# Second-half layer norm, transposes and gates placed behind the first half's gate sums, maxima and scores

### What is the reference?

```python
q = layernorm(x); k = v = ctx
ig = concat([q, k, v]) @ Wi + bi
fg = concat([q, k, v]) @ Wf + bf
F = cumsum(log_sigmoid(fg))              # over the 64 tokens
log_D[s, t] = F[s] - F[t] + ig[t]        # t <= s, else -inf
m[s] = max_t log_D[s, t]
D = exp(log_D - m)
C = (q_h @ k_h.T) / sqrt(16) * D         # per head
n = max(abs(C.sum(-1)), exp(-m))
h = (C / (n + eps)) @ v_h                # then a norm per head
x = x + h
# then: x + w3(silu(w1(ln(x))) * w2(ln(x))), 8-bit activations, ternary weights
```

### What was edited?

On VectorE, `layer_norm(1)` moves from ahead of `forget_sums(0)` to behind `split_maximum(0)`. On ScalarE, `make_kbd(0)` and `lay_maximum(0)` move ahead of the two evacuations of the second half's qT. On TensorE, `transpose_q(2)`, `transpose_q(3)` and `gates_of_q(1)` move behind `scores(0)`, in the place of six warming matmuls, and the nine warming matmuls ahead of `lay_maximum(0)` become twelve.

```diff
@@ ScalarE
             inverse_deviation(1)
             log_forget(0)
             lay_heads(0)
+            make_kbd(0)
+            lay_maximum(0)
             evacuate_qT(2)
             evacuate_qT(3)
-            make_kbd(0)
-            lay_maximum(0)
             weight_sum(0)
             log_forget(1)
             weight_sum(1)
@@ VectorE
             token_statistics(0)
             layer_norm(0)
             token_statistics(1)
-            layer_norm(1)
...
             forget_sums(0)
             running_maximum(0)
             split_maximum(0)
+            layer_norm(1)
             mean_of_v(0)
             first_heads_v(0)
             forget_sums(1)
@@ TensorE
             gates_of_ctx(0)
             gates_of_q(0)
             gates_of_ctx(1)
-            transpose_q(2)
-            transpose_q(3)
-            keep_warm(9, 6)
+            keep_warm(12, 6)
...
             lay_maximum(0)
-            gates_of_q(1)
             pe.wait_ge(s["kbd0_ready"], KG)
             scores(0)
-            keep_warm(6, 6)
+            transpose_q(2)
+            transpose_q(3)
+            gates_of_q(1)
             mask_decay(0)
             mask_decay(1)
```

### What did one profiled run look like?

The page is one execution under the profiler, slowest core; times in us unless marked ns, Lnnn a source line. Parts: engine busy times, 40 slices in busy tenths (PEclk is TensorE's granted clock), DMA queues, the critical chain, the costliest instruction groups (busy, mean ns, idle before and its releaser), DMA issues.

```text
span 97.3 us, 3094 instructions
## 1 busy us (share of the span) xinstructions
PE 83.1 (85%) x1215; PEld 48.8 (50%) x1215; DVE 75.3 (77%) x184; ACT 66.7 (69%) x126; POOL 69.7 (72%) x127
## 2 busy tenths in 40 slices
PE   5999997999999999999873999679069999998650
PEld 1334973733866956865741334234055555455430
DVE  1067799999398776589699989998993999999650
ACT  0312697995986888897596876949915688899500
POOL 7950007998999999887998996822578177986850
PEclk9999999999999999999995569999966999999999
DMA  2899994159921000000000000050140055276304
GB/s 15 260 383 344 411 398 162 53 109 400 357 65 24 0 3 7 10 0 7 0 7 0 0 0 0 0 108 0 25 86 0 7 108 104 65 175 141 108 0 162
DMA packets 12978, 9.97 MB, mean 103 GB/s; under 512 B 7821, under 2 KB 11661, under 8 KB 12965
## 3 DMA queue, kind: packets, MB, share of 16 engines
q1 hardware_dynamic: 12352, 9.37, 31.6%
q10 hardware_dynamic: 612, 0.42, 2.2%
HBM read 6.97 MB, written 1.25 MB: 84 GB/s over the span
## 4 chain that ended last, share of the span: by engine, by line
POOL 37%; DVE 32%; issue 11%; ACT 7%; DMA 5%; PE 4%; POOLq 1%; DVEq 0%; ACTq 0%
POOL vbd L340 6%; DMA xs<-x 5%; DVE fs L1017 4%; DVE kbd L1043 4%; POOL hq L472 3%; DVE st L777 3%; POOL w1f L380 3%; POOL w2f L380 3%; POOL hw L401 3%; DVE q L788 3%; POOL w2f L389 3%; POOL w1f L389 3%; POOL vbd L349 2%; POOL fs L463 2%; POOL C L479 2%
## 5 line engine op out<-in xcount | busy, mean ns | idle before, releaser
L1073 PE MATMUL bank<-warm 128*128 128x512 bf16 x63 | 17.9, 439 | 1.3 <-DVE warm L771 1.2
L977 DVE TENSOR_TENSOR C<-wide,D 128x512 f32<-128x512 f32 x16 | 10.3, 685 | 4.2 <-PE wide L1129 3.9
L1073 PEld LDWEIGHTS bank<-warm 128*128 128x128 bf16 x63 | 6.8, 112 | 10.7 <-issue 5.0
L703 ACT ACTIVATE sil<-wide,ts 128x1024 f32<-128x1024 f32 x8 | 8.9, 1108 | 4.6 <-PE wide L1273 2.5
L1043 DVE TENSOR_TENSOR kbd<-wide,sil 128x1024 f32<-128x1024 f32 x8 | 9.8, 1224 | 2.1 <-PE wide L1273 1.7
L636 ACT ACTIVATE D<-wide 128x512 f32<-128x512 f32 x16 | 9.3, 592 | 2.4 <-PE wide L1150 2.1
L472 POOL TENSOR_SCALAR hq<-kbd,fs 128x1024 f16<-128x1024 f32 x6 | 6.7, 1118 | 5.7 <-DVE fs L1020 5.4
L1273 PE MATMUL wide<-w1q,xqT 128*128 128x512 bf16 x32 | 9.1, 410 | 1.4 <-DVE xqT L942 0.7
L1192 PE MATMUL bank<-vbd,C 128*64 128x34 f32 x256 | 9.2, 226 | 1.0 <-DVE C L977 1.0
L1017 DVE TENSOR_REDUCE fs<-kbd 128x1 f32<-128x1024 f32 x8 | 9.8, 1220 | 0.3
L1273 PE MATMUL wide<-w2q,xqT 128*128 128x512 bf16 x32 | 9.7, 431 | 0.0
(11 more groups left out here) (149 smaller groups left out, 186.5 us busy)
## 6 DMA issues: line engine op xcount, KB each, us to landing
xs<-x SPq DMA_DIRECT2D x2, 512.0 KB, 6.3
kT<-ctxT SPq DMA_DIRECT2D x2, 512.0 KB, 7.5
vs<-vpair SPq DMA_DIRECT2D x2, 512.0 KB, 8.8
w1f<-w1T SPq DMA_DIRECT2D x1, 1024.0 KB, 11.7
w2f<-w2T SPq DMA_DIRECT2D x1, 1024.0 KB, 4.9
w3f<-w3T SPq DMA_DIRECT2D x1, 1024.0 KB, 7.9
out<-C SPq DMA_DIRECT2D x8, 128.0 KB, 1.8
gd<-gparts SPq DMA_DIRECT2D x2, 96.0 KB, 3.2
```

The costliest lines, as they stand in the source:

```text
L703: a.activation(sil[:, i % 2, :], wide[0][:, :], ACT.Silu, scale=ts[:, 7, i:i + 1]).then_inc(s["sil_ready"], 1)
L977: v.tensor_tensor(C[:, c % 2, :], bank[2 + c % 2][:, :], D[:, c % 3, :], ALU.mult).then_inc(s["C_ready"], 1)
L1073: mm(bank[b][:, :], warm[:, 0:P], warm[:, :], start=True, stop=True)
```

### What were the times without the change?

| | |
|---|---|
| median of 3 runs | 99.29 us (99.21 to 100.29) |
| profiled execution | 99.08 us, span 97.3 us |
| TensorE (matmuls) busy | 83.1 us, 85% |
| VectorE busy | 75.3 us, 77% |
| GpSimd busy | 69.7 us, 72% |
| ScalarE busy | 66.7 us, 69% |
| shares of the chain that ended last | GpSimd 37%, VectorE 32%, issue 11%, ScalarE 7%, DMA 5%, TensorE 4% |
| granted TensorE clock, mean | 0.947 |

### What was predicted before the run?

GpSimd's waits from the second half's gate split to the head norm, beside the chunk loop, were taken to bound the opening. GpSimd's split 0.9 us later, unrecovered, gave +0.9 us: 100.2 us, range 99.2 to 101.3 us.

### Did it help?

The edit cost 1.5% of the run time.

| | before | changed |
|---|---|---|
| median | 99.35 us (98.81 to 100.29, 6 runs) | 100.69 us (100.31 to 101.69, 6 runs) |
| ratio | | 1.0152, 95% interval 1.0085 to 1.0218 |
| profiled execution | 99.08 us, span 97.3 us | 101.25 us, span 99.5 us |
| granted TensorE clock, mean | 0.947 | 0.927 |
| chain, share of the span | GpSimd 37%, VectorE 32%, TensorE 4% | GpSimd 28%, VectorE 24%, TensorE 25% |

The change makes the kernel slower by 1.34 us. The profiled execution of the changed kernel is one of its longer ones, 2.2 us over that of before; the trace splits this into two parts.

A forecast was written before the change was run, and what follows sets the result against it.

The forecast's parts named there:

- Slower, by 0.9 us, to 100.2 us: Whole kernel: GpSimd's split of the second half starts 0.9 us later, with no idle time behind it to recover this.
- The layer norm hid in the wait for ScalarE, so moving it wins 0.6 us and not 1.4: VectorE, opening: gate sums also need ScalarE's logarithm, ending at 13.18 us, so their scan starts near 13.2 instead of 13.80.
- The layer norm takes 1.38 us in its new place too: VectorE, opening: the moved second layer norm, 1.38 us, follows the maxima at 16.0 us and ends near 17.4 us.
- The second half's gates are late and gm comes near 22.5 us: TensorE, opening: gates end near 20.5 us instead of 17.93; gate value near 22.5 us, GpSimd's split 0.7 to 1.1 us later.
- The chunk loop slips by 0.85 us because the first decay is late: Chunk loop: first decay near 23.4 us, 1.9 us later; TensorE's warming matmuls hid about a us, leaving 0.85 us.
- GpSimd might catch up for less VectorE traffic, 98.7 us: Rival, opening: delayed GpSimd work meets less VectorE traffic and catches up, keeping the 0.6 us won; no separate chance given.
- The feed-forward part is shifted whole: After the opening: GpSimd has no idle time to recover, so the feed-forward part moves by the full 0.9 us.

### Why was the prediction right, and where it was not?

The main cause of the measured 1.34 us is that the change delays the second half's gate value gm, which GpSimd's queue waits for in the opening: it was ready at 22.61 us in place of 21.01, and GpSimd began to split it at 22.77 us in place of 21.74. The moved layer norm and the place behind the scores both delay it, and each alone is enough for most of that: with the transposes and gates moved ahead of the scores they waited for the layer norm instead (gates from 19.10 us against 19.07), and with the layer norm put back alone they still waited for the scores (from 19.89 us with the clock held; with both edits from 18.74 us, against 16.89 before). A second thread is late with gm, the centring of the first half's values, which ended at 22.65 us in place of 21.65. The split starts 0.16 us behind gm, as it does wherever GpSimd stood idle for gm, so gm held it; without gm the centring, behind which it starts 0.09 us later where the centring holds it, would have let it go only about 0.03 us sooner (an estimate). GpSimd has no idle time between there and the head norm, so its rounding of the weights started 1.02 us later in the profiles (30.99 against 29.97 us), 1.25 us when counted from the end of the token statistics, and the rest of the kernel was shifted whole. With twelve warming matmuls added late in both kernels and the granted clock alike, the changed kernel's span was 97.3 us and that of before 95.85 us, and in the profiles of this pair 1.40 of these 1.45 us were there when the weights' rounding started.

- *Slower, by 0.9 us, to 100.2 us.* Direction right; 1.34 us measured, 100.69 us, inside the range. The sum was too small by a third, and what it lacked is in the opening: GpSimd's split came 1.03 us later, 1.26 us when counted from the end of the token statistics, for the 0.9 us of the forecast.
- *The layer norm hid in the wait for ScalarE, so moving it wins 0.6 us and not 1.4.* Right. The forget scan starts at 12.95 us instead of 13.80, of which 0.23 us are an earlier start of the whole execution. VectorE idles 0.82 + 0.41 us in the place that the layer norm had filled; before, it idled 0.51 us there, waiting for the inverse deviation. That is 0.72 us of VectorE time lost for good.
- *The layer norm takes 1.38 us in its new place too.* This term was mis-sized: it took 2.04 us. At 15.67 us it starts together with GpSimd's kbd (15.75 to 17.25 us), where it had run before against nothing. Of its four operations the two that began while kbd ran took 0.71 and 0.78 us, the first and the last 0.40 us. With the mean of the values made ahead of the gate sums, it again ran beside kbd and took 2.43 us. In the changed kernel this delays the mean of the values; the transposes of q began right behind the scores at 17.23 us and ran without a pause. The Trainium skill's page "SBUF — State Buffer", section "SBUF: two separate sides", says that VectorE in a two-port mode and GpSimd share one pair of ports as an exclusive lock, so that one blocks while the other runs. The trace shows the lengthening, 2.04 us against 1.38 us, and not the lock itself, nor in which mode VectorE ran.
- *The mean of the values, which the prediction left out of the sum.* It starts at 17.64 us instead of 16.52. The account closes: 0.72 us of lost idle time and 0.66 us of slower layer norm, less 0.23 us of earlier start, make 1.15 us; measured 1.12 us. The centring follows at 19.22 us instead of 18.17.
- *The second half's gates are late and gm comes near 22.5 us.* Right as a mechanism, but too short. The gates were expected to end at 20.5 us, though the terms named add up to 20.3; measured 19.07 + 1.08 = 20.15 us, or 20.38 with the 0.23 us of earlier start put back. From there to gm the forecast left 2.0 us, and it took 2.46 us: gm was ready at 22.61 us, or 22.84 at an equal start, 0.34 us behind the forecast, and that is the part which the 0.9 us lacked. With gm on time the sum would have missed nearly as much, since the centring, which it left out, ended at 22.65 us. Before, the stretch from ScalarE's first step behind the gates (18.64 us) to gm (21.01 us) already took 2.37 us; the changed kernel's took 2.40. With the layer norm put back ahead of the gate sums and the gates left behind the scores, the time stayed at 100.73 us. With warming matmuls added to that kernel to hold the clock, the span was 97.4 us, as against 97.3 us for the changed kernel, although the values were centred early: late gates are enough by themselves. That kernel's gates are a little later than the changed one's, as putting the norm back also delays the first half's maxima and scores (maxima from 16.63 us against 16.16).
- *The chunk loop slips by 0.85 us because the first decay is late.* The decay was predicted well (23.4 us, measured 23.15), but it was not the last thing that held the loop. TensorE waited 1.38 us for the centred values, ran its six warming matmuls from 22.80 us (21.79 before) and began the next chunk's mask at 24.19 us (23.18 before). The slip is 1.01 us, 1.24 at an equal start, and the step that failed is its cause: the values came last, not the decay. The decay would have held it almost as long. With the norm put back and the values early, TensorE waited 1.16 us for the decay and began the mask 0.63 us behind the decay's start; by the same 0.63 us the changed kernel's mask could have begun near 23.78 us (an estimate), 0.83 us later than before at an equal start, which is the forecast's 0.85.
- *GpSimd might catch up for less VectorE traffic, 98.7 us.* It did not: the centring took 3.43 us against 3.48.
- *The feed-forward part is shifted whole.* Up to 70 us yes. Behind it the late return of the clock added 1.2 us to the profiled execution of the changed kernel over that of before, but the fallen clock costs both kernels: with the idle stretch there filled by twelve warming matmuls the kernel before took 97.63 us and the changed one 99.20 us, and the difference was 1.57 us, not smaller.

What stays open: how much the late values would cost by themselves, with gm early, since the layer norm that delays them delays gm too; the estimate from the distances above, nearly the whole, is not shown by a run. ScalarE's new order was not undone by itself. And with warming matmuls added, the median with the norm put back and the gates ahead of the scores (99.24 us) is no better than with the norm late (99.22 us); only the spans of executions of alike clock tell them apart (96.7 against 97.1 us, ranges 96.4 to 97.0 and 97.0 to 97.4).

### What carries over to other kernels?

When an operation is moved, look at what it stood in: one that filled a wait costs nothing there and its whole length elsewhere, and it may meet another engine's traffic in the new place. List every result that the next long queue of work waits for, with its time of readiness, not just the one that came last; here two were within 0.04 us of each other, and bringing back the values alone gave nothing (100.73 us against 100.69). Where a line has no idle time to tell who released it, compare its distance from each candidate with the distances in traces where only one can have been the last. And compare orders at a like granted clock, by spans, since a gap of TensorE can cost more than the order under test.

### What did the runs show of the hardware?

The clock was the surprise. In the kernel before, eight of the 51 executions that were timed beside the other kernels had a mean clock of 0.96 or more, and their median span was 95.9 us; the 43 others, at 0.926 to 0.948, had 97.3 us. Twelve matmuls on zeros in TensorE's idle stretch of 3.1 us near 70 us made the kernel 1.35 us faster (ratio 0.9881, 0.9847 to 0.9914) and kept the clock at 1.00 from 68 to 90 us, with a median span of 95.85 us.

With the norm put back and the gates ahead of the scores, a gap of 1.65 us on TensorE in the opening was followed by a fall of the clock and executions of 104 us. Once fallen, it could stay down through the chunk loop. In the 117.7 us execution with the norm put back, by stretch:

```profile
26.00:46.00 20.00, 20.00 (x331) 13.36 (x332) 11.22 (x26) 10.88 (x22) 17.04 (x28) 0.56 0.09 25
46.00:56.00 10.00, 10.00 (x193) 7.25 (x190) 3.22 (x10) 5.10 (x12) 1.99 (x3) 0.50 0.01 2
```

TensorE is shown busy all the time there, at the lower of its two levels, and VectorE and ScalarE wait for it. The Trainium skill's page "TensorE: Matmul & The Clock Gate", section "What's actually happening", says that the gate follows how busy the array has been and knows only these two states; the values of 0.50 and 1.00 in the stretches agree. Why the clock stayed down while TensorE is shown busy for 10.00 of 10 us, the trace does not show. Filling the gap ahead of the maxima did not hold the clock in five of ten executions with the norm put back and the gates behind the scores; which gap made it fall there is open.
